# Three pairs of steps change places in the turn of a gated delta rule stage

**Profile.** One profiled execution on the slowest core, in us unless ns is written; L12 is line 12 of the kernel. 1 busy time (PEld: TensorE's weight loads), 2 busy tenths in 40 slices (PEclk: granted clock), 3 DMA queues, 4 the chain that ended last, 5 costly groups with the idle time before them and its releaser, 6 DMA issues. The chain is left out here.

```text
span 3400.3 us, 80350 instructions
## 1 busy us (share of the span) xinstructions
PE 3001.8 (88%) x30285; PEld 2118.3 (62%) x30304; DVE 2621.7 (77%) x4703; ACT 2294.7 (67%) x5791; POOL 1836.6 (54%) x2109
## 2 busy tenths in 40 slices
PE   6999788637999999999999999999999999993186
PEld 4666565415677776767777677777777777762143
DVE  3444469884788888888888888888888888886896
ACT  4444320145788888888888888888888888874554
POOL 1111167404676776767777676777767677660000
PEclk9999999867999999999999999999999999996599
DMA  5000011101011010110101001011011110001201
GB/s 198 13 13 2 1 39 42 32 21 38 20 34 44 20 39 20 45 33 20 39 20 45 33 25 34 20 45 33 27 33 25 41 33 26 33 14 50 99 1 50
DMA packets 42875, 119.18 MB, mean 35 GB/s; under 512 B 6032, under 2 KB 10256, under 8 KB 39184
## 3 DMA queue, kind: packets, MB, share of 16 engines
q1 hardware_dynamic: 42512, 114.25, 10.6%
HBM read 109.70 MB, written 4.54 MB: 34 GB/s over the span
## 5 line engine op out<-in xcount | busy, mean ns | idle before, releaser
L2085 DVE SCALAR_TENSOR_TENSOR delta_F<-delta_bank,delta_cw,delta_F 128x510 f32<-128x510 f32 (+1 forms) x512 | 381.4, 745 | 57.0 <-ACT delta_far L1896 40.3
L2093 DVE TENSOR_TENSOR delta_Pb<-delta_bank,delta_lev 128x512 f16<-128x512 f32 x448 | 310.5, 693 | 142.4 <-PE delta_bank L2426 142.4
L2400 PE MATMUL delta_bank<-delta_xh,delta_qkvh 128*128 128x512 f16 x1024 | 391.1, 382 | 4.6 <-DVE delta_qkvl L2058 3.1
L2400 PE MATMUL delta_bank<-delta_xl,delta_qkvh 128*128 128x512 f16 x1024 | 391.1, 382 | 0.0
L2400 PE MATMUL delta_bank<-delta_xh,delta_qkvl 128*128 128x512 f16 x1024 | 390.8, 382 | 0.0
L1630 POOL TENSOR_SCALAR_AFFINE_SELECT delta_LA<-delta_LA 128x512 f32<-128x512 f32 x128 | 81.2, 635 | 540.5 <-DVE delta_LA L2123 522.8
L1650 POOL TENSOR_TENSOR delta_F<-delta_F,delta_far 128x506 f32<-128x506 f32 x256 | 284.8, 1112 | 107.0 <-DVE delta_F L2085 107.0
L2110 DVE CAST delta_XT<-delta_bank 128x512 f16<-128x512 f32 x384 | 263.1, 685 | 70.2 <-PE delta_bank L2445 69.9
L1890 ACT ACTIVATE delta_F<-delta_bank,delta_cw 128x512 f32<-128x512 f32 x256 | 175.0, 684 | 199.5 <-PE delta_bank L2400 198.7
L2385 PE MATMUL delta_bank<-delta_zh,delta_xh 128*128 128x256 f16 x1024 | 280.2, 274 | 0.6 <-ACT delta_gz L1918 0.6
L2385 PE MATMUL delta_bank<-delta_zh,delta_xl 128*128 128x256 f16 x1024 | 279.9, 273 | 0.0
(11 more groups left out here) (380 smaller groups left out, 9987.7 us busy)
## 6 DMA issues: line engine op xcount, KB each, us to landing
delta_Gb<-g_rows SPq DMA_DIRECT2D x64, 512.0 KB, 5.3
delta_st_qkv<-in_Wqkv SPq DMA_DIRECT2D x17, 1024.0 KB, 8.6
conv_T<-filters SPq DMA_DIRECT2D x32, 256.0 KB, 3.1
delta_st_zo<-in_Wz SPq DMA_DIRECT2D x16, 512.0 KB, 9.5
delta_st_zo<-in_Wout SPq DMA_DIRECT2D x16, 512.0 KB, 6.6
ffn_ahead_W<-in_W SPq DMA_DIRECT2D x2, 4096.0 KB, 17.1
conv_ahead_C<-in_ctx_rev SPq DMA_DIRECT2D x1, 6144.0 KB, 27.8
attn_xt<-in_xT SPq DMA_DIRECT2D x8, 512.0 KB, 4.2
```

The lines of the kernel that those rows point to most:

```text
L2085: ve.scalar_tensor_tensor(dst, src, cw_tap(i, 3 - lag), dst, ALU.mult, ALU.add)\
L2093: ve.tensor_tensor(left(Pb[:, lvl, :, :], lvl), comp(bank[5], lvl), bc(lev[:, lvl, :].rearrange("p (n s) -> p n s", s=1 << lvl), 1, 8), AL ...
L2400: ins = te.matmul(bk[:, :], ww[:, QKV[job], kc, :], xx[:, kc, tok:tok + 512], start=(m == 0), stop=(m == 11))
```

**Starting point.**

| | before |
|---|---|
| time, median of 3 | 3402.29 us (3402.06 to 3403.86) |
| profiled execution | 3402.06 us, span 3400.3 us |
| PE, PEld busy | 3001.8 us (88%), 2118.3 us (62%) |
| DVE, ACT, POOL busy | 2621.7 us (77%), 2294.7 us (67%), 1836.6 us (54%) |
| granted TensorE clock, mean | 0.954 |

**Task.**

```python
mixed_qkv = jnp.einsum('bsh,ch->bcs', hidden_states, Wqkv)
z = jnp.einsum('bsh,vh->bsv', hidden_states, Wz).reshape(bsz, seq_len, NVH, DV)
...
mixed_qkv = jax.nn.silu(_causal_depthwise_conv(mixed_qkv, conv_w)[:, :, :seq_len])
...
def step(state, inp):
    q_t, k_t, v_t, g_t, b_t = inp
    state = state * jnp.exp(g_t)[..., None, None]
    kv_mem = jnp.einsum('bhkv,bhk->bhv', state, k_t)
    delta = (v_t - kv_mem) * b_t[..., None]
    state = state + k_t[..., None] * delta[..., None, :]
    out = jnp.einsum('bhkv,bhk->bhv', state, q_t)
    return (state, out)
...
core_n = core * lax.rsqrt(var + EPS) * norm_w
core_n = core_n * jax.nn.silu(z.astype(jnp.float32))
return jnp.einsum('bsv,hv->bsh', core_n, Wout)
```

**Modification.** On ScalarE, `level_x(2, 1)` goes from ahead of `silu_job("v1")` and `next_qkv(2)` to behind them, and `output_squares(0, 0)` and `level_x(3, 1)` change places. On VectorE, `add_out(0, -1)` and `refined(1)` change places. Nothing else is different.

```diff
@@ the order of ScalarE's turn
                 gate(1)
-                level_x(2, 1)
                 silu_job("v1")
                 next_qkv(2)
+                level_x(2, 1)
                 sc.preload_act_table_set("natural_log_exp_and_others")
                 key_norm()
                 next_z(0)
                 next_z(1)
                 decays(0, 2)
+                output_squares(0, 0)
                 level_x(3, 1)
-                output_squares(0, 0)
@@ the order of VectorE's turn
                 level_p(3, 1)
+                refined(1)
                 add_out(0, -1)
-                refined(1)
                 next_z(0)
                 next_z(1)
                 add_out(1, -1)
```

**Forecast.** The prediction took TensorE to set the pace in the 64 turns of the delta stage. Its terms summed to 3402 + 17 + 14 = 3433 us, lowered to 3431 us for catching up, with a range of 3412 to 3448 us.

**After the run.** Change in run time: +1.0%.

| | before | after |
|---|---|---|
| time, median of 4 runs each, taken together | 3402.18 us (3401.75 to 3403.86) | 3438.37 us (3433.97 to 3439.40) |
| profiled execution's span | 3400.3 us | 3437.2 us |
| PE, DVE, ACT busy | 3001.8, 2621.7, 2294.7 us | 3012.3, 2629.4, 2289.1 us |
| granted TensorE clock, mean | 0.954 | 0.954 |

The kernel became slower: ratio 1.0103, 95% interval 1.0086 to 1.0120. The instructions of every engine are as many as before, and the mean granted clock is the same.

A forecast was written before the change was run, and what follows sets the result against it.

The forecast's parts named there:

- That TensorE sets the pace: Delta stage: TensorE busy 35.00 of 35.00 us per turn, so earlier VectorE or ScalarE work gains nothing, TensorE waits count fully.
- 0.35 us in each of 48 ordinary turns, 17 us: VectorE swap: `add_out(0)` frees w2's bank later, so TensorE stands still 0.3 to 0.4 us per ordinary turn.
- The slack of 0.27 us: Before the change, `add_out(0)` ends at 1516.48 and w2 starts on TensorE at 1516.75.
- The early `Wl16` brings nothing: VectorE swap: it brings forward `Wl16` for `output_second`, which was there in time already.
- `level_x(2)` hides in ordinary turns: ScalarE: behind the SiLU of v1, the copy stays just inside the slack in an ordinary turn.
- `level_x(2)` costs 0.8 to 0.9 us in the 16 cast turns: ScalarE: copy behind SiLU and weight cast ends near 1620.7, TensorE wants it at 1619.46; partly hidden, 14 us left.
- the VectorE swap hides largely behind it there: Cast turns: the VectorE swap's delay is hidden largely behind the delay from `level_x(2)`.
- The move of the squares: ScalarE: `output_squares(0)` ahead of `level_x(3)` delays that copy about half a microsecond, over a microsecond in hand: 0.
- The discount for engines that catch up: Total lowered from 3433 to 3431 us, since an engine that was held up may catch up some.
- The strongest way to the other side: Stalls let VectorE and ScalarE draw ahead, TensorE's small waits vanish; about 3396 us, no separate chance given.
- The total: Whole kernel: 3402 + 17 + 14 = 3433 us, taken as 3431 us, range 3412 to 3448 us.

**Why the prediction was right, and where its terms were not.**

The main cause of the loss, 28 of some 36 us, is one swap on VectorE. `add_out(0)` reads the PSUM bank (one of the buffers that matmuls write to) in which TensorE is to begin the output projection w2. With `refined(1)` put ahead of it, it ends 0.60 us later. TensorE, for which the profile shows no idle time in these turns, had 0.22 us in hand and stands for 0.38 us in every ordinary turn, that is, in each of the three turns of every four in which ScalarE doesn't cast the first three parts of the next head's qkv weights. With that swap alone the kernel took 3432.43 us against 3404.78 us. With the swap kept and only two of w2's matmuls moved behind the next products of the recurrence, it took 3398.61 us. Most of the rest is `level_x(2)`, the copy of a product that TensorE reads next: in the turns with the cast (cast turns) it comes too late. With that move alone the kernel took 3411.71 us against 3404.78 us.

- That TensorE sets the pace, so that earlier work elsewhere is worth nothing and each of its waits counts in full: right for the swap. Ordinary turns grew by 0.40, 0.30 and 0.49 us, on average 0.40 us, for a visible stall of 0.38 us. In cast turns a new wait did not count in full, as said below.
- 0.35 us in each of 48 ordinary turns, 17 us: measured 0.40 us, 19 us. Right. The slack of 0.27 us, counted from the end of `add_out(0)` to the start of w2, was 0.22 us in effect: after the change w2 starts 0.05 us behind that end.
- The early `Wl16` brings nothing: right. With the bank's wait taken away, the turns with the swap are as long as before, not shorter.
- `level_x(2)` hides in ordinary turns: right. With that move alone they kept 34.59, 34.69 and 34.48 us. In the changed kernel the copy ends at 1527.69 and TensorE asks for it at 1528.15, so 0.46 us was in hand.
- `level_x(2)` costs 0.8 to 0.9 us in the 16 cast turns, and the VectorE swap hides largely behind it there: the sum of the two was right (0.85 us, 14 us), the split was not. This is the term that was mis-sized. The move alone costs 0.47 us. By the starts TensorE loses 1.28 us to the copy and saves 0.52 us that it lost to the residual, of which some 0.4 us was counted, and 0.29 us that it waited for w2's bank in these turns already, which was not counted. The swap then adds its own 0.38 us behind it, and isn't hidden: 0.47 + 0.38 = 0.85 us. That the two errors cancelled was luck.
- The move of the squares delays the next copy by half a microsecond with over a microsecond in hand, and is worth 0: the worth was right, the delay was not. That move alone gave a ratio of 1.0002 (0.9993 to 1.0012). But in one turn of every four, in which ScalarE casts the z weights, the delay was 1.0 us, and of the 1.11 us in hand 0.07 us was left. With all three moves in and w2 begun later, TensorE waited 0.18 us for that copy in these turns.
- The discount for engines that catch up, 2 us: there is none. Turn after turn has the same length, to 0.01 us in nearly all. In each turn VectorE and ScalarE wait for a product of TensorE and so stand in the same place relative to it again: ahead of the residual VectorE waits 1.24 us in an ordinary turn, before the change and after it. The strongest way to the other side, stalls that let the others draw ahead, therefore did not come about.
- The total, +31 us as the sum and +29 us forecast: measured +36.2 us, inside the range. The turns gave +33.4 us: 18.0 us in 45 ordinary turns, 12.8 us in 15 cast turns, and 2.6 us in the first turn and the last but one, where the pipeline fills and drains. The remaining +3.7 us lie ahead of the first turn's `output_variance`, which came at 892.8 us before and at 896.5 us after. In the six other kernels that were run it came between 894.6 and 899.2 us, at 896.0 us in the one with the squares moved alone, which takes no longer than before. So most of these 3.7 us can't be put down to the change, and what share the filling of the pipeline has stays open.

A rule of the Trainium skill, "SBUF — State Buffer", section "SBUF: two separate sides", bears on why the SiLU of v1, behind which `level_x(2)` now stands, comes late in cast turns: it says that a VectorE operation with two SBUF inputs and a GpSimd operation that reads SBUF exclude one another for the whole of an instruction. The trace of before agrees. The VectorE weight cast (L2058, both inputs in SBUF) takes 0.68 us where it is alone and up to 1.57 us here. The GpSimd sum for v1 (L1650), for which the SiLU waits, takes 1.52 us beside it and 1.08 us in the turns without it.

**What to carry to other kernels.**

Where one engine has no idle time, an order on another engine is judged by one list: for each result, when the full engine asks for it, and how much is in hand. A step that frees a buffer belongs on that list as well as one that makes data, and a swap costs its delay less what is in hand, times the turns. Waits that follow one another don't add: a new wait first swallows the old ones behind it, so each must be read from the starts of the instructions, turn by kind of turn, before it is priced. And a move that costs nothing may do so only because another stall covers it: take the stall away, and it shows.

**What was not expected of the hardware.**

- The bracketed wait of a matmul understates the loss where matmuls overlap: 0.22 us in the bracket, 0.38 us by the starts (0.60 us apart instead of 0.22 us).
- Each added wait was the same in all turns of a kind. With the VectorE swap alone the three ordinary turns, 34.59, 34.69 and 34.50 us long before, all became 34.99 us.
- Two 128x512 f16 matmuls of w2 moved behind the next products, with the VectorE swap in, took 6 us off 3404.78 us (ratio 0.9983, 0.9974 to 0.9993). The wait of 0.29 us for w2's bank, which the cast turns of the kernel before already had, accounts for 16 x 0.29 = 4.6 us of it.
